# The stores of x1 and of the gated tiles move from SyncE's queue to GpSimd's

**Profile.** One profiled execution on the slowest core, in us unless ns is written; L12 is line 12 of the kernel. 1 busy time (PEld: TensorE's weight loads), 2 busy tenths in 40 slices (PEclk: granted clock), 3 DMA queues, 4 the chain that ended last, 5 costly groups with the idle time before them and its releaser, 6 DMA issues.

```text
span 1997.4 us, 40607 instructions; the slowest of 8 cores (1972.2 to 1997.4 us)
## 1 busy us (share of the span) xinstructions
PE 1934.6 (97%) x15360; PEld 898.7 (45%) x15360; DVE 910.1 (46%) x819; ACT 662.6 (33%) x1003; POOL 163.0 (8%) x292
## 2 busy tenths in 40 slices
PE   5999999999999999999899999999999999999998
PEld 2544444444444444444444444444444444444443
DVE  6852003777778787778773210122101221026565
ACT  3651224656665566555432211122111121100000
POOL 1113100000000000000002310122100110000000
PEclk9999999999999999999999999999999999999999
DMA  8989644666676666666726960477602454058993
GB/s 221 222 158 156 105 98 110 135 150 163 168 170 165 159 154 169 151 146 160 163 49 116 153 99 27 90 114 116 113 34 51 75 79 103 32 159 242 266 265 114
DMA packets 142393, 270.60 MB, mean 135 GB/s; under 512 B 20352, under 2 KB 75904, under 8 KB 140160
## 3 DMA queue, kind: packets, MB, share of 16 engines
q1 hardware_dynamic: 78656, 164.17, 31.1%
q0 software_dynamic: 47616, 75.52, 26.1%
q10 hardware_dynamic: 15936, 28.32, 4.1%
HBM read 281.46 MB, written 61.96 MB: 172 GB/s over the span
## 4 chain that ended last, share of the span: by engine, by line
PE 89%; DMA 4%; SPq 3%; issue 2%; DVE 1%; ACT 1%; DVEq 0%; ACTq 0%
PE ps_g L634 32%; PE ps_g L623 20%; PE ps_g L731 17%; PE ps_g L818 6%; PE ps_y L818 6%; PE ps_y L663 2%; DMA x1r<-x_dr 2%; DMA xin<-x 2%; PE ps_y L716 2%; PE ps_y L709 2%; PE ps_t L650 2%; SPq L456 1%; SPq L446 1%; PE ps_y L672 1%; PE ps_y L680 1%
## 5 line engine op out<-in xcount | busy, mean ns | idle before, releaser
L634 PE MATMUL ps_g<-xnt,wsl 128*128 128x512 bf16 x3072 | 677.5, 382 | 12.0 <-DVE x1h L1086 5.2
L623 PE MATMUL ps_g<-xnt,wsl 128*128 128x512 bf16 x2048 | 484.3, 381 | 6.2 <-issue 4.0
L634 PEld LDWEIGHTS ps_g<-xnt,wsl 128*128 128x128 bf16 x3072 | 300.4, 98 | 377.3 <-issue 28.2
L1086 DVE SCALAR_TENSOR_TENSOR hid<-ps_g,pack_sb,gat 128x512 bf16<-128x512 f32 x182 | 136.6, 751 | 612.8 <-PE ps_g L634 612.7
L1049 DVE TENSOR_TENSOR tsb<-ps_t,pbf_sb 128x2048 bf16<-128x2048 f32 x128 | 292.8, 2287 | 159.5 <-PE ps_t L650 158.0
L731 PE MATMUL ps_g<-wd,hid 128*128 128x512 bf16 x1456 | 318.7, 379 | 2.4 <-DVE hid L1086 2.4
L853 ACT ACTIVATE gat<-ps_g,pack_sb 128x512 bf16<-128x512 f32 x192 | 131.8, 689 | 470.5 <-PE ps_g L634 470.4
L623 PEld LDWEIGHTS ps_g<-xnt,wsl 128*128 128x128 bf16 x2048 | 185.7, 98 | 220.7 <-issue 33.1
L731 PEld LDWEIGHTS ps_g<-wd,hid 128*128 128x128 bf16 x1456 | 141.6, 98 | 174.6 <-issue 5.1
L908 ACT ACTIVATE gst<-ps_g,pack_sb 128x512 bf16<-128x512 f32 x64 | 44.1, 689 | 294.5 <-PE ps_g L731 294.5
L842 ACT ACTIVATE sx<-ps_g,pack_sb 128x512 bf16<-128x512 f32 x128 | 88.2, 689 | 150.2 <-PE ps_g L623 150.2
(11 more groups left out here) (68 smaller groups left out, 1184.3 us busy)
## 6 DMA issues: line engine op xcount, KB each, us to landing
x1r<-x_dr SPq DMA_DIRECT2D x512, 128.6 KB, 5.9
wsl<-wgr POOLq DMA_DIRECT2D x96, 256.0 KB, 4.0
wsl<-wur POOLq DMA_DIRECT2D x96, 256.0 KB, 4.3
x_dr<-x1h SPq DMA_DIRECT2D x128, 128.8 KB
xin<-x SPq DMA_DIRECT2D x32, 512.0 KB, 10.6
xg_dr<-yt SPq DMA_DIRECT2D x16, 1024.0 KB, 14.7
wd<-wdt POOLq DMA_DIRECT2D x48, 256.0 KB, 6.5
xnt<-xg_dr SPq DMA_DIRECT2D x12, 1024.0 KB, 10.4
```

Source lines behind the costliest of these rows:

```text
L623: ins = e.matmul(ps[:, :], w[:, 128 * k:128 * (k + 1)], xnt[:, TOK * k + 512 * p:TOK * k + 512 * (p + 1)], start=(k == 0), stop=(k == NK - 1))
L634: ins = e.matmul(ps[:, :], w[:, 128 * k:128 * (k + 1)], xnt[:, lo:lo + 512], start=(k == 0), stop=(k == NK - 1))
L1086: e.scalar_tensor_tensor(hid_of(nb, mh)[:, 512 * p:512 * (p + 1)], ps_g[no[key] % 2][:, :], cns[:, 2:3], gat[:, lo:lo + 512], ALU.mult, AL ...
```

**Timings so far.**

| what | value |
|---|---|
| time, median of 3 runs | 1992.39 us (1991.88 to 2110.52) |
| profiled execution: its time | 1998.95 us |
| its span, slowest core | 1997.4 us (cores 1972.2 to 1997.4) |
| PE busy | 1934.6 us, 97% |
| DVE busy | 910.1 us, 46% |
| ACT busy | 662.6 us, 33% |
| POOL busy | 163.0 us, 8%, 292 instructions |
| SP's queue (q1) | 78656 packets, 164.17 MB, 31.1% of 16 engines' span |
| GpSimd's queue (q0) | 47616 packets, 75.52 MB, 26.1% |
| x1r loads | 512, 128.6 KB each, median 5.9 us from issue to landing |
| yt stores | 16, 1024 KB each, 14.7 us to landing |

**Task.**

```python
xn = _layernorm(x)                                   # x: 16 x 2048 x 1024
x1, x2 = split(xn @ in_proj_w.T + in_proj_b)         # 2048 channels each
u  = silu(causal_conv(x1, conv_w, taps=4) + conv_b)
h  = dA * h + dB * u_t ;  y = einsum(h, C)           # scan over 2048 steps
s  = (y * silu(x2)) @ out_proj_w.T + out_proj_b
g  = silu((silu(xn @ wg.T) * (xn @ wu.T)) @ wd.T)    # 3072 hidden
return x + s * g
```

**Change tried.** The x1 stores and the yt stores become two functions that GpSimd's program calls right after certain slab loads; SP's program keeps the loads of x1r and e. Waits and transfers themselves are the same.

```diff
+        def store_x1(e, i, h):
+            if h == 0:
+                e.wait_ge(zero_done, 2)
+                e.wait_ge(act_evac, taken["x1", i, NP - 1])
+            for k in range(4 * h, 4 * h + 4):
+                lo = XH * h + 512 * (k % 4) + 1
+                e.dma_start(out=x1_dr[i, :, k, :, :].rearrange("d g t -> g d t"),
+                            in_=x1_of(i)[:, lo:lo + XU]).then_inc(x1_out[2 * (i % 2) + h], 16)
+
+        def store_yt(e, i):
+            e.wait_ge(gate_done, i + 1)
+            e.dma_start(out=xg_dr[i], in_=yt[:]).then_inc(xg_out, 16)
...
-            store_x1(0, 0)
-            store_x1(0, 1)
             e.wait_ge(gemm_done, no["f2", 0, 7, 1] + 1)
             for k in range(NRP):
                 load_x1r(0, k)
-            store_x1(1, 0)
-            store_x1(1, 1)
             for k in range(NRP, 8):
                 load_x1r(0, k)
...
                     load_e(i + 2)
-                    store_x1(i + 2, 0)
                 if i + 1 < NI:
                     load_x1r(i + 1, 7)
                 if i + 2 < NI:
-                    store_x1(i + 2, 1)
-                if i >= 1:
-                    e.wait_ge(gate_done, i)
-                    e.dma_start(out=xg_dr[i - 1], in_=yt[:]).then_inc(xg_out, 16)
-                if i + 2 < NI:
                     for k in range(NRP):
                         load_x1r(i + 2, k)
-            e.wait_ge(gate_done, NI)
-            e.dma_start(out=xg_dr[NI - 1], in_=yt[:]).then_inc(xg_out, 16)
...
+            x1_behind = {("x1", 3): 0, ("x2", 0): 1, ("up", 1, 0): NI - 2, ("x2", NI - 3): NI - 1}
+            x1_behind.update((("x2", i + 1), i + 2) for i in range(NI - 4))
+            yt_behind = {("up", 1, 0): NI - 5, ("gate", 1, 2): NI - 4, ("gate", 1, 4): NI - 3,
+                         ("up", 1, 5): NI - 2, ("up", 1, 8): NI - 1}
+            yt_behind.update((("x2", i + 1), i - 1) for i in range(1, NI - 4))
             for w in range(49, first + 4):
                 load_slab(w)
+                if slabs[w] in x1_behind:
+                    for h in range(2):
+                        store_x1(e, x1_behind[slabs[w]], h)
+                if slabs[w] in yt_behind:
+                    store_yt(e, yt_behind[slabs[w]])
```

More of the change, by code:

```diff
@@ L438, in sync_program @@
             load_e(1)
[L440 to L447, removed]
             def load_x1r(i, k):
```

**Effect.** Run time went up by 0.98%.

The changed kernel is slower: the ratio of its time to that of the kernel before is 1.0098, 95% interval 1.0076 to 1.0120, some 19 us.

A forecast was written before the change was run, and what follows sets the result against it. TensorE, busy 97% of the span, was taken as the bound. Most of 5.0 us of x1r waits, perhaps as much again of clock drops, against zero to 2 us of delay, gave some 4 us less: 1988 us, between 1980 and 1998.

The forecast's parts named there:

- That the new order would not be felt by TensorE: Recurrent stage: stores wait as before and slab loads are issued well ahead, so an estimated zero to 2 us of delay.
- That the same bytes are the same load: Stores moved from SP's to GpSimd's queue: the bytes moved stay the same; no extra DMA time was reckoned.
- The gain, most of 5.0 us of waits for x1r and a little of the clock: Recurrent stage: most of 5.0 us in four convolution waits for x1r goes, plus some short clock drops; some 4 us less.
- 8.7 us earlier: SP's queue, each head: 6.66 us of x1 stores and 2.00 us of gated-tile store go, so sixteen x1r loads leave earlier.
- perhaps as much again: Recurrent stage: short clock drops that follow idle time, perhaps saving as much again as most of the 5.0 us.
- GpSimd's issues as a small cost: GpSimd's queue: nine more issues a head at 0.53 us, about 5 us of a 45 us head.
- The way to the slower side: GpSimd's queue carries x1 rows slower; a convolution waits about 3 us in 16 heads, 48 us, 2040 us; slower: chance 0.05.

**Why the prediction was wrong.**

The forecast was 1988 us, some 4 us less. The kernel became 1.0% slower.

- **That the new order would not be felt by TensorE** (an estimate of zero to 2 us of added delay, as the same bytes move and GpSimd is idle). This step failed. The main cause: the x1 stores on GpSimd's queue delay TensorE's own instruction fetches, DMA packets of 16 KB with 256 instructions each. TensorE stopped for want of instructions for 14.7 us a core in the recurrent stage, against 5.0 us before, every time at the same place in 256 instructions and until 1.45 us (median) after an instruction packet had landed. Of the 14.6 us by which the stage became longer (708.6 to 723.2 us in the mean of the cores), 9.7 are these stops, an estimated 2.1 are time at half clock, and 2.8 are not assigned. With the x1 stores alone put back on SP's queue the stops were 4.8 us and the stage as long as before (708.7 us), though the kernel's ratio to the one before stayed at 1.0031; with the yt store alone put back the stops were 18.0 us and the ratio 1.0080.
- **That the same bytes are the same load.** They were not, and the transfers did not stay the same: SP's queue moved x1 in packets of 1030 bytes that held 56.2 us of 16 DMA engines, GpSimd's in gathered packets of 4120 bytes with three of 16 bytes, for 79.3 us. Most of that difference came of the crowding, since the same gathered packets held 60.5 us when the stores were spread in time. With all stores out as soon as the data was there, the engines were full from 16 to 40 us of each head, where they had had a gap from 20 to 32 us, while SP issued the second half of the x1 stores and yt (0.90 and 2.2 us an issue).
- **The gain, most of 5.0 us of waits for x1r and a little of the clock.** The 5.0 us were of the slowest core; the mean of the eight cores was 1.4 us, and 1.2 us after the change. So the prize was smaller than the sum had it. Nor did the loads leave 8.7 us earlier: the first of a head's sixteen left 1.5 us earlier and the last 0.1 us, as SP's queue now waited for the x1 stores to land (82 us a core in the stage, 6 before). The sum is also loose: with the "perhaps as much again" taken in full its terms come to some 6 to 9 us, and without it to 2 to 5; for the 4 us between it gives no reason. With the stores on GpSimd's queue split into four by channel groups the kernel did come out at 0.9980 of the time before, about 4 us less, with waits for x1r at 0.0 us, stops at 3.8 us and 6.0 us at half clock in place of 10.7. The size of the forecast was right for that kernel, by terms of other sizes than the forecast had, and not for the one that was made.
- **GpSimd's issues as a small cost.** That held: 0.70 us for an x1 store in place of the 0.53 us reckoned, and even 32 issues in 15.6 us of a head cost nothing.
- **The way to the slower side,** that GpSimd's queue moves the x1 rows more slowly, saw the slower rows and the loads that wait for them, but not where they would cost: it had the convolutions wait for x1r about 3 us a head, and these waits did not grow (1.4 us a core in the whole stage before, 1.2 after).

What stays open is which property of the x1 stores weighs most. Splitting them changed the packets and the pace at once; pacing alone, with the gathered packets kept, took away the stops between 28 and 40 us of a head (9.2 to 0.1 us), but moved others to its end and the next one's start, 12.6 us in all. The length of the stretch in which the DMA engines are full does not decide it alone: it was 8 us with the paced stores, and 10 us in the kernel before, which had 5.0 us of stops. The Trainium skill, "DMA: Bandwidth & Descriptors", section "Queues, rings and completion order", says that each DMA engine takes turns, packet by packet, between the queues that have work, where a packet typically holds some 9 to 17 descriptors, and so need not be what the profile counts as one. By it a second data queue with large packets would lengthen what a fetch waits for. No run here separates that from the plain load.

**What to carry to other kernels.**

Moving a transfer to another engine's queue can change its packets and takes away the pace that the old queue's issues imposed; before calling it free, look at the DMA engines' share in slices of the loop, not as a mean over the stage (0.62 and 0.69 here), and at the packet counts by size. TensorE's waits that the profile can't explain, at unlike products, are worth placing in the count of all its instructions, semaphore waits included: if they fall at one place in each 256 (here at 187 to 191), the instruction stream itself is late, and it too comes by DMA. Splitting the stores, which changed the packets and took the burst away, turned the same move from a loss of 1.0% into a gain of 0.2%.

**What the runs showed of the hardware that was not expected.**

- An instruction stream of TensorE that is not hidden: stops of up to 3.9 us in the stage, and 5.0 us a core even in the kernel before, mostly in the first 4 us of a head (3.9 us), after the x1r loads have filled the DMA engines.
- A stop costs twice: after many of them the granted clock fell to half (0.5, 1.2 of 2.4 GHz) for 3.4 or 6.8 us, so that eight products took 3.31 us in place of 1.90. Of the 30 times that it fell in the changed kernel's stage, over all cores, 25 began within 3 us of a stop's end.
- How long an issue takes SP depends on what else is queued: an x1 store took 0.90 us (mean), 1.26 us with the yt store alone on GpSimd's queue, and 1.53 us with the same x1 stores going out once more there. The yt store took SP 2.2 us behind its own x1 stores, and 0.40 us with those on GpSimd's queue.
- The same store of [128 x 515] elements left as packets of 1030 bytes from SP's and ScalarE's queues (63 and 56 ns each), and of 4120 and 16 bytes from GpSimd's (310 and 15 ns in a burst, 235 and 12 ns paced); cut to 32 channels, GpSimd's packets were of 2060 bytes (107 ns).
